# The last rounds of attention scores in a graph layer: four rounds of 8, 10, 8 and 8 blocks in place of three of 18, 10 and 6

## What was changed

The list of the last quarter's rounds is cut anew; an assertion names one more group that carries a round. The blocks 64 to 98 were taken in rounds of 18 (64 to 82, at the group WAIT), 10 (82 to 92, at JOIN) and 6 (92 to 98, at LATE). Now they are taken in rounds of 8 (64 to 72, at WAIT), 10 (72 to 82, at the group before JOIN), 8 (82 to 90, at JOIN) and 8 (90 to 98, at LATE).

```diff
     ROUNDS = [(k, b0, b1, lo) for k in range(KB - 1) for b0, b1, lo in ((0, 32, 0), (32, 64, 32), (64, 98, 64))]
-    ROUNDS += [(KB - 1, b0, b1, lo) for b0, b1, lo in ((0, 32, 0), (32, 64, 32), (64, 82, 64), (82, 92, 64),
-                                                       (92, 98, 64))]
+    ROUNDS += [(KB - 1, b0, b1, lo) for b0, b1, lo in ((0, 32, 0), (32, 64, 32), (64, 72, 64), (72, 82, 64),
+                                                       (82, 90, 64), (90, 98, 64))]
...
-    assert sorted(ROUNDS_AT)[-3:] == [WAIT, JOIN, LATE] and all(ROUNDS[r][1] >= SA for r in ROUNDS_AT[JOIN])
+    assert sorted(ROUNDS_AT)[-4:] == [WAIT, JOIN - 1, JOIN, LATE] and all(ROUNDS[r][1] >= SA for r in ROUNDS_AT[JOIN])
```

## The program it belongs to

```python
x_t = x @ W2.T
er = (x * att_r).sum(-1)[dst]
f_srt = jnp.concatenate([x[src], edge_attr], axis=-1) @ W1.T
el = (f_srt * att_l).sum(-1)
e = jax.nn.leaky_relu(er + el, 0.01)
e_max = segment_max(e, dst, num_segments=N)
ex = jnp.exp(e - e_max[dst])
denom = segment_sum(ex, dst, num_segments=N)
m = x_t[src] * (ex / denom[dst])[:, None]
out = segment_sum(m, dst, num_segments=N) + bias
out = (out - mean(out)) * rsqrt(var(out) + 1e-5) * gamma + beta
return layernorm(x + out)
```

## Where the time went without the edit

| | before |
|---|---|
| time, median of 3 (lowest to highest) | 938.18 us (938.15 to 939.76) |
| profiled execution's own time, and its span | 939.82 us, 938.1 us |
| TensorE (PE) busy | 375.7 us, 40% |
| VectorE (DVE) busy | 776.5 us, 83% |
| ScalarE (ACT) busy | 533.0 us, 57% |
| GpSimd (POOL) busy | 627.6 us, 67% |

### Profiler output for the unedited kernel

One profiled execution on the slowest core, in us unless ns is written; L12 is line 12 of the kernel. 1 busy time (PEld: TensorE's weight loads), 2 busy tenths in 40 slices (PEclk: granted clock), 3 DMA queues, 4 the chain that ended last, 5 costly groups with the idle time before them and its releaser, 6 DMA issues.

```text
span 938.1 us, 9922 instructions
## 1 busy us (share of the span) xinstructions
PE 375.7 (40%) x2274; PEld 350.6 (37%) x2274; DVE 776.5 (83%) x1781; ACT 533.0 (57%) x2027; POOL 627.6 (67%) x629
## 2 busy tenths in 40 slices
PE   1799799420676666667860654500000000000000
PEld 1689599400675666667860644400000000000000
DVE  7986999695778889888882877525999999999997
ACT  1322242100566666866761745404479999999997
POOL 4767887777777777777777740457777777777200
PEclk9996555555777778877875875555555555555555
DMA  5879448631523323323321321127656877887543
GB/s 202 316 231 320 135 125 304 164 95 41 188 60 67 71 62 66 72 64 67 78 64 33 69 44 26 42 72 265 227 196 219 300 268 270 292 305 254 179 156 147
DMA packets 90111, 144.36 MB, mean 154 GB/s; under 512 B 64564, under 2 KB 65675, under 8 KB 86110
## 3 DMA queue, kind: packets, MB, share of 16 engines
q1 hardware_dynamic: 62400, 86.76, 27.5%
q0 software_dynamic: 23184, 41.91, 16.4%
q10 hardware_dynamic: 4468, 15.07, 4.8%
HBM read 100.85 MB, written 46.03 MB: 157 GB/s over the span
## 4 chain that ended last, share of the span: by engine, by line
DVE 46%; POOL 23%; PE 12%; issue 10%; DMA 6%; ACT 3%; SPq 0%; DVEq 0%; POOLq 0%
POOL xs L734 19%; DVE prod L1563 8%; DVE xs L1556 6%; DVE xs L1553 6%; PE psA L1051 5%; DVE xs L1550 4%; PE psG L1062 4%; DVE xs L1549 3%; POOL xs L688 3%; DVE yard L1410 2%; DVE prod L1273 2%; DVE elb L1276 2%; DMA xs<-in_x_dram 2%; DVE yard L1424 2%; ACT yard L885 1%
## 5 line engine op out<-in xcount | busy, mean ns | idle before, releaser
L734 POOL DMA_INDIRECT xs<-in_x_dram,srcb x392 | 403.3, 1029 | 128.9 <-issue 127.1
L939 ACT ACTIVATE xs<-xs,arx 128x64 f32<-128x64 f32 (+1 forms) x748 | 249.6, 426 | 7.3 <-DVE arx L1571 7.3
L688 POOL DMA_INDIRECT xs<-slot_rows,qidx x196 | 195.2, 996 | 86.4 <-issue 57.6
L1051 PE MATMUL psA<-yard,xs 128*65 128x128 f32 x784 | 123.5, 318 | 28.3 <-DVE yard L1410 23.1
L1051 PEld LDWEIGHTS psA<-yard,xs 128*65 128x65 f32 x784 | 108.7, 165 | 33.0 <-DVE yard L1410 24.9
L1062 PE MATMUL psG<-w,yard 65*128 65x129 f32 x784 | 112.1, 298 | 0.2 <-DVE yard L1424 0.2
L1062 PEld LDWEIGHTS psG<-w,yard 65*128 65x128 f32 x784 | 107.0, 215 | 0.5 <-DVE yard L1424 0.5
L1410 DVE TENSOR_SCALAR yard<-iota,lrb,wb 128x128 f32<-128x128 f32 x392 | 106.0, 358 | 1.3 <-PE psA L1051 0.8
L872 ACT COPY yard<-psA 65x384 f32<-65x384 f32 x132 | 61.0, 462 | 72.6 <-PE psA L1051 53.1
L983 PEld LDWEIGHTS psG<-att,xs 128*128 128x128 f32 x416 | 92.4, 325 | 14.8 <-ACT xs L791 14.8
L983 PE MATMUL psG<-att,xs 128*128 128x2 f32 x416 | 88.1, 334 | 12.4 <-ACT xs L791 12.4
(11 more groups left out here) (256 smaller groups left out, 649.3 us busy)
## 6 DMA issues: line engine op xcount, KB each, us to landing
home<-in_x_dram SPq DMA_DIRECT2D x13, 1664.0 KB, 11.9
out_dram<-xs SPq DMA_DIRECT2D x13, 1664.0 KB, 6.8
slot_rows<-yard SPq DMA_DIRECT2D x64, 192.0 KB, 2.3
xs<-in_x_dram ACTq DMA_DIRECT2D x23, 512.0 KB, 4.4
yard<-in_x_dram SPq DMA_DIRECT2D x14, 832.0 KB, 7.6
xs<-in_x_dram,srcb POOLq DMA_INDIRECT x392, 2.4
xs<-slot_rows,qidx POOLq DMA_INDIRECT x196, 3.6
attr_rows<-in_edge_attr_dram SPq DMA_DIRECT2D x1, 3125.0 KB, 19.7
```

The costliest lines, as they stand in the source:

```text
L688: gp.indirect_dma_start(to, None, table, bass.IndirectOffsetOnAxis(ap=numbers, axis=0)).then_inc(s, 16)
L734: gp.indirect_dma_start(xs[:, g % RING, 0:D], None, x[:, :], bass.IndirectOffsetOnAxis(ap=srcb[:, g:g + 1], axis=0)).then_inc(s_gs[c % GS] ...
L939: ins = A.activation(wt[i % WR][0:np_, j, :], wt[i % WR][0:np_, j, :], ACT.Identity, bias=fin[i % FN][0:np_, 2, j:j + 1], scale=fin[i % FN ...
L1051: ins = T.matmul(psA[0:E1, u % 2, j * BK:(j + 1) * BK], xs[:, (k * EP + b0 + j) % RING, :], hotw[u % 4][:, j, :], start=True, stop=True)
```

## Expected

It took serial hand-overs among VectorE, TensorE and ScalarE, with no gather waited for, as the bound. Late sums 3.7, slow sums 1.3 and products 0.6 gave 5.6 us; 938.2 + 5.5 = 943.7 us, between 941.2 and 945.6.

## Timing with the edit

The kernel now needs 0.72% more time.

The kernel takes 944.95 us (median of 4, 943.62 to 946.93) against 938.16 us (median of 4, 936.61 to 939.76): 6.8 us or 0.72% more, ratio 1.0072 with a 95% interval of 1.0060 to 1.0085. The profiled execution after took 943.62 us, the shortest of its kernel, and the one before 939.82 us, longer than any of the four of its own; so the two spans, 938.1 and 941.9 us, differ by only 3.8 us.

The account below looks back on a forecast made before the run.

Parts of the forecast that it names:

- No gather was waited for: First changed round: starts at 541.91 us straight after VectorE's window and mask work, so fewer blocks don't start it sooner.
- The smaller first round gains 1.4 us: VectorE, first changed round: multiplying and summing 8 blocks in place of 18 moves everything behind 1.4 us ahead.
- The added exponential waits for ScalarE's root and a table load: Added round, group before the join: after the root (558.95 us) and a 1.28 us load, the exponential comes at about 560.2.
- TensorE's sums start 3.7 us late: TensorE, group before the join: sums begin at about 561.8 us in place of 558.10, after exponential, transpose, copy and placements.
- Only ScalarE's order was reckoned as the hold: ScalarE, added round: only after the root of the group two before can it load the exponential's table, 1.28 us.
- TensorE is slow after the wait: TensorE, after some 5 us idle: six blocks take 2.82 us rather than 1.50, and the products lose about 0.6.
- The delay stays up to the end: From the run ends on: one chain of hand-overs and then gathers, so the delay stays, 938.2 + 5.5 = 943.7 us.
- The sum: Matmuls that spread the run ends start 3.7 + 1.3 + 0.6 = 5.6 us late; the kernel takes 943.7 us.
- its high end: Top of the range, 945.6 us: TensorE at its slow speed in the matmuls that spread the run ends as well.
- The strongest rival: New round fits VectorE's waits, 1.4 us kept: 936.8 us; chances given were 0.03 for faster, 0.08 for within 0.2%.

## Looking back

### Why the prediction was right, and where it was short

The forecast was 943.7 us, slower, and the kernel takes 944.95. The main cause of the loss is the added round of 10 blocks, which stands in order on every engine in the group before the join. In the profiles that group's sums on TensorE (its first matmuls) start 3.33 us later than before, counted from VectorE's first multiply of the first changed round (541.91 us before, 541.70 after). Another 1.69 us are lost from there to the copy that opens the run factors (VectorE's joining of runs), because TensorE is slow after waiting for the round. With that round alone, and the last two rounds as they were, the kernel took 944.22 us, 1.0071 of the time before, and the whole change 1.0072. The new sizes alone left the stage as long as it was: 77.44 us from the first multiply to the first gather of the last stage, 77.51 before.

- **No gather was waited for, so that the smaller first round starts no sooner.** Right: it follows the mask work directly, at 541.70 us (541.91 before).
- **The smaller first round gains 1.4 us.** Right: TensorE's first sums came 6.38 us after the first multiply (548.08 - 541.70), before 7.86 (549.77 - 541.91): 1.48 us.
- **The added exponential waits for ScalarE's root and a table load, and TensorE's sums start 3.7 us late.** Right in size, 3.33 us, and right for the profiled execution, where the scores were ready at 556.97 us and the exponential started at 559.42, behind a load of 1.28 us. The Trainium skill ("ScalarE: Activation LUTs", "What ACT_TABLE_LOAD costs") gives about 1283 ns for the load and 1380 ns for a drain with it; the trace agrees with the first, and shows no room for the second, as 1.31 us lie between the root's end and the exponential.
- **Only ScalarE's order was reckoned as the hold.** This step was incomplete. With the exponential moved ahead of the squares and the root, the kernel took 945.08 us, no less than with the change. The added round's first transpose lies in TensorE's queue behind the sums and products (the first and second matmuls) of the groups before, and in that run the scores waited 4.45 us for it. VectorE's order took some of the rest: it copied the round's weights only behind the norms of an earlier group, 0.64 us after their transpose had ended. Where TensorE was kept busy ahead of the stage, with the change, the scores waited only 0.40 us; there the exponential started 2.43 us after its scores were ready, behind the root and the load as forecast, and the sums still started 2.2 us later than before.
- **TensorE is slow after the wait, 1.3 us on the sums and 0.6 us on the products.** Right as a mechanism, and near in size for the profile after: the sums took 2.82 us (1.50 before) and the products 1.90 (1.50 before), after waits of 4.67 and 1.15 us. With 16 matmuls that nobody reads put into that wait, the sums took 1.64 us, and the kernel 942.45 us, which is 4.6 us more than its own kernel before (937.82) in place of 6.8. The granted clock was 1.00 (2.4 GHz) between 557 and 565 us there, and 0.57 in the profile after, with the wait left empty. The Trainium skill ("TensorE: Matmul & The Clock Gate", "Part 1: The HAM clock gate") says that "the default state is throttled, and activity releases the throttle"; these two clocks agree. With the added round alone the clock stayed low in spite of work: TensorE was busy for all of the 8 us from 549 to 557 us and was granted 0.50 (1.2 GHz).
- **The delay stays up to the end.** Nearly: 5.02 us at the run factors, 4.44 at the first gather of the last stage. At the join the round of 8 is 0.35 us shorter than that of 10, the matmuls behind it gave back 0.54 us as TensorE's speed rose sooner, and the round of 8 near the end is 0.32 us longer than that of 6.
- **The sum.** Two of its terms were short, both for TensorE's clock, which I took from the one trace before and held fixed. The first is the late start of the sums, 3.7 us. In the profiles with the added round alone, with the exponential moved, and with the wait filled, TensorE was granted 0.50 to 0.52 between 549 and 557 us (0.70 before, 0.87 in the profile after); its queue came free later, and the sums started 4.8, 4.3 and 4.9 us late. The second is the slow speed behind the wait, 1.9 us. In the two of these that leave the wait empty the clock was at 0.50 from 565 to 573 us as well, and from the sums to the run factors 7.54 us passed, 3.60 more than before; the matmuls that spread the run ends, whose slow speed the forecast had only in its high end, took 2.28 us in place of 1.22 with the exponential moved. In these two the first gather of the last stage stood 7.1 and 7.0 us later than before, in place of 4.4. This goes with the median's 6.8 us; that it makes the whole of what the profile after lacks is argued and not shown, since only one execution of each run has a trace, and the start of the stage varies as well. That the median fell within the range up to 945.6 us is in part luck: one of the four executions took 946.93.
- **Two slips.** The terms add up to 3.7 + 1.3 + 0.6 = 5.6 us, and the forecast took 5.5. And the added round's own multiply and sum on VectorE (0.89 and 0.82 us in the profile after) have no term; they cost nothing there, as VectorE waits 1.69 us for TensorE right behind them.

The strongest rival, that the new round would fit into VectorE's waits, fell: VectorE's waits in this stretch grew (1.69, 1.72 and 4.13 us, before 2.78 and 2.26), because the round itself waits for two other engines.

What stays open: the 1.6 us by which the new sizes alone were slower in the median (939.38 against 937.82 us) with an unchanged stage, and how much of the 6.8 us is TensorE's lower clock. Filling the wait before the group's sums took back 2.2 of the 6.8 us; a pair with TensorE kept busy ahead of the stage too, without and with the change, stood 5.5 us apart, but wasn't equally fast in both.

### What to carry to other kernels

Cutting a unit of work in two pays only if the first part can start sooner or the second part fits beside other work; here nothing waited for the data, and the added part's hand-overs between VectorE, TensorE and ScalarE were serial. Before adding a step to a pipeline in which every engine keeps its order, look at each engine's queue at that point and not only at the one that seems to hold: where two routes are nearly the same length (here ScalarE's root and table load, and TensorE's queue), shortening one gained nothing (945.08 us against 944.95). A wait that leaves TensorE empty can make the next matmuls slower (2.82 us in place of 1.50 for six blocks' sums here), and the price belongs in the sum. One trace fixes that price badly: from the sums to the run factors 5.63 us passed in one profile and 7.54 in two others.

### What the runs showed of the hardware

TensorE's speed in one and the same stretch differs between executions: the products behind the first sums took 1.66 us in the profile of the whole change and 2.79 us with the added round alone, where the program up to there is the same. In the first the granted clock was 1.00 (2.4 GHz) from 551 us on, with the sums begun at 548.08; in the second it stayed at 0.50 (1.2 GHz) up to 557 us, with the sums begun at 548.69 and TensorE busy from there on.

It also falls quickly. With 26 matmuls put ahead of the stage without the change (they took 5.97 us at a clock of 1.00), TensorE then waited 3.48 us, and the next transpose took 0.44 us at 0.50, as in the kernel before, where TensorE had done nothing for 9.42 us; the added round's first transpose, directly behind other matmuls, took 0.27. With 1.08 and 1.16 us of waiting around one short transpose after 16 added matmuls in 3.73 us, the sums took 2.64 us in one run, while a single wait of 1.15 us left them at 1.64 in another.
